# Experts stage of a fused network: logits of the next chunk inside a tile, and routing steps on VectorE two groups earlier

**Profiler page.** One profiled execution on the slowest core, in us unless ns is written; L12 is line 12 of the kernel. 1 busy time (PEld: TensorE's weight loads), 2 busy tenths in 40 slices (PEclk: granted clock), 3 DMA queues, 4 the chain that ended last, 5 costly groups with the idle time before them and its releaser, 6 DMA issues.

```text
span 1293.9 us, 18688 instructions
## 1 busy us (share of the span) xinstructions
PE 1030.7 (80%) x5218; PEld 775.8 (60%) x5218; DVE 882.2 (68%) x2410; ACT 509.1 (39%) x1097; POOL 458.7 (35%) x502
## 2 busy tenths in 40 slices
PE   1448763838878989899989996759989979999995
PEld 1325532515567878766666664438878856657664
DVE  5778948578969898756366535868888856546633
ACT  2224363214335555633333223425555553242330
POOL 3514551303657777700000004746777740000000
PEclk9757976657979999999999997979999989999998
DMA  6000000000000000000000000000000000000002
GB/s 201 0 1 1 0 1 0 1 0 0 1 0 2 0 0 1 1 1 1 1 1 1 1 1 1 0 0 1 1 0 0 1 1 1 1 1 1 1 1 65
DMA packets 6316, 9.33 MB, mean 7 GB/s; under 512 B 624, under 2 KB 4720, under 8 KB 6000
## 3 DMA queue, kind: packets, MB, share of 16 engines
q1 hardware_dynamic: 6256, 8.58, 2.1%
HBM read 6.48 MB, written 2.10 MB: 7 GB/s over the span
## 4 chain that ended last, share of the span: by engine, by line
PE 25%; issue 22%; DVE 4%; POOL 3%; ACT 2%; POOLq 0%; DVEq 0%; ACTq 0%
PE PS L733 8%; PE PS L862 5%; PE PS L828 4%; PE PS L792 1%; PE PS L854 1%; PE PS L816 1%; PE PS L817 1%; DVE acc L1620 1%; PE PS L715 1%; POOL X L507 1%; POOL xn L504 1%; POOL xn L501 1%; PE PS L837 1%; DVE gate_s L1592 0%; ACT prod L1128 0%
## 5 line engine op out<-in xcount | busy, mean ns | idle before, releaser
L1128 ACT ACTIVATE prod<-PS,gate_s 128x192 f32<-128x192 f32 x512 | 185.4, 417 | 141.5 <-PE PS L733 105.6
L733 PE MATMUL PS<-wqkv_h,xt_h 128*128 128x384 f32 x512 | 186.7, 365 | 29.8 <-ACT prod L1128 19.2
L733 PE MATMUL PS<-wqkv_h,xt_l 128*128 128x384 f32 x512 | 173.8, 339 | 0.0
L733 PE MATMUL PS<-wqkv_l,xt_h 128*128 128x384 f32 x512 | 173.7, 339 | 0.0
L1167 ACT ACTIVATE p_t<-PS 128x512 f32<-128x512 f32 (+3 forms) x160 | 83.7, 532 | 223.3 <-PE PS L819 132.7
L463 POOL TENSOR_TENSOR prod<-prod 128x384 f32<-128x384 f32 x128 | 129.5, 1012 | 81.3 <-ACT prod L1128 76.3
L1620 DVE SCALAR_TENSOR_TENSOR acc<-PS,gate_s,acc 128x192 f32<-128x192 f32 x384 | 140.2, 408 | 17.0 <-PE PS L733 14.2
L862 PEld LDWEIGHTS PS<-late,mx_s 128*128 128x128 f32 x1024 | 135.8, 197 | 25.2 <-issue 18.0
L828 PE MATMUL PS<-p_t,qkv 128*65 128x512 f32 (+3 forms) x320 | 146.1, 540 | 0.0
L1691 DVE TENSOR_TENSOR mx_s<-PS,att_t 128x512 f32<-128x512 f32 x128 | 86.7, 687 | 81.2 <-PE PS L854 69.5
L862 PE MATMUL PS<-late,mx_s 128*128 128x128 f32 x1024 | 139.5, 281 | 2.5 <-DVE X L1699 2.5
(11 more groups left out here) (263 smaller groups left out, 2012.9 us busy)
## 6 DMA issues: line engine op xcount, KB each, us to landing
out_dram<-X SPq DMA_DIRECT2D x1, 2048.0 KB, 8.7
raw<-wqkv_dram SPq DMA_DIRECT2D x1, 1536.0 KB, 6.7
late<-late_dram SPq DMA_DIRECT2D x1, 1088.0 KB, 8.8
raw<-split_dram SPq DMA_DIRECT2D x1, 896.0 KB, 9.3
early<-early_dram SPq DMA_DIRECT2D x1, 745.5 KB, 4.8
w_gx<-w_in_dram SPq DMA_DIRECT2D x8, 1.0 KB, 4.2
w_ga<-w_a_dram SPq DMA_DIRECT2D x8, 1.0 KB, 2.5
X<-x_dram SPq DMA_DIRECT2D x2, 0.5 KB, 9.5
```

The costliest lines, as they stand in the source:

```text
L733: last = nc.tensor.matmul(bank(4 + g % RING)[:, 0:2 * QKV], x_part[:, par, tok], w_part[:, cols], start=(m == 0), stop=(m == 2))
L1128: nc.scalar.activation(prod[:, t % 2, 2 * m + h, :], bank(4 + g % RING)[:, h * QKV:(h + 1) * QKV], ACT.Copy, scale=gate_s[:, par, t, e:e + ...
```

**Timings so far.**

- median of 3 runs: 1295.74 us (1294.86 to 1302.13)
- profiled execution, its own time: 1295.94 us
- its span: 1293.9 us
- TensorE matmul busy: 1030.7 us (80%)
- VectorE busy: 882.2 us (68%)
- ScalarE busy: 509.1 us (39%)
- GpSimd busy: 458.7 us (35%)
- mean granted TensorE clock: 0.898

**Reference program.**

```python
logits = _normalize(flat, -1) @ _normalize(sim_matrix, 0) - jax.nn.sigmoid(gates)
gated = jax.nn.relu(logits)
...
_, fb_idx = jax.lax.top_k(logits, MIN_EXPERTS)
...
rw = jax.nn.softmax(masked_logits, axis=-1)
q = jnp.einsum('bte,bted->btd', rw, jnp.einsum('btc,ecd->bted', hidden_states, q_proj))
k = jnp.einsum('bte,bted->btd', rw, jnp.einsum('btc,ecd->bted', hidden_states, k_proj))
v = jnp.einsum('bte,bted->btd', rw, jnp.einsum('btc,ecd->bted', hidden_states, v_proj))
```

**Patch.** The logits of the next chunk, which came between tile 0 and tile 1 of the projections, come inside tile 0, ahead of its sixth group (`g == 5`). The routing steps had one place each, after VectorE's groups 4 to 15 of a chunk (counted through its four tiles of four groups). Now the first nine stand one group earlier (3 to 11), the tenth too (12), and the last two stand two groups earlier (12 and 13), so that two steps share place 12 and nothing stands at 14 and 15.

```diff
-                def project(c, par, t):
+                def project(c, par, t, between=None):
 
                     tok = slice(t * P, (t + 1) * P)
                     for g in range(E // 2):
+                        if g == 5 and between:
+                            between(c + 1, 1 - par)
                         bank_left(c, t, g)
...
                     if ahead:
                         to_xt(c + 1, 1 - par)
-                    project(c, par, 0)
-                    if ahead:
-                        logits(c + 1, 1 - par)
+                    project(c, par, 0, logits if ahead else None)
                     project(c, par, 1)
...
                 ROUTE_STEPS = 12
+                ROUTE_PLACES = (3, 4, 5, 6, 7, 8, 9, 10, 11, 12, 12, 13)
...
                         def between(m):
                             if t == 0 and m == 0:
                                 low_part(c + 1, 1 - par)
-                            if t > 0:
-                                for step in range(ROUTE_STEPS):
-                                    if step * (CT - 1) * groups // ROUTE_STEPS == (t - 1) * groups + m:
-                                        route(c + 1, 1 - par, step)
+                            for step, place in enumerate(ROUTE_PLACES):
+                                if place == groups * t + m:
+                                    route(c + 1, 1 - par, step)
```

**After the run.** Change in run time: +2.7%.

The changed kernel takes 1332.69 us (median of 4 runs, 1325.21 to 1336.02) beside 1295.55 us of the kernel before: a ratio of 1.0269, 95% interval 1.0241 to 1.0297. It is 37 us slower.

A forecast was written before the change was run, and what follows sets the result against it. It took VectorE to set the pace: freed engines wait for it, the moved stall is a near draw, and filled short waits win 1.5 to 8 us, giving 1290 us, 1279 to 1300 in 8 cases of 10.

The forecast's parts named there:

- a possible gain of 21 us: Chunk ends of both expert stages: about 1.5 us of TensorE waits at each of 14, at most 21 us, giving 1274 us.
- a near draw: Tile 0, sixth group: a VectorE stall of about 1.7 us appears while the one of 1.65 us behind the logits goes.
- The routing work is only reordered on VectorE: Both expert stages: VectorE's routing work only changes order, so engines freed by an earlier gate then wait for VectorE.
- the sum: Timeline around tile 0's sixth group: logits end about 464.9, the group reaches VectorE about 465.8, needed near 464.1.
- 0.1 to 0.6 us per chunk are won: Tile 1: routing steps start earlier and fill short waits, 14 times, a gain of 1.5 to 8 us.
- The way to the other side: Strongest slower case: TensorE idles for the low part, paired steps starve banks, 0.6 us per chunk, 1304 us; slower 0.13.
- the ring: The ring of banks, claimed to be starved by two routing steps put together at one place; part of 0.6 us per chunk.

**Why the prediction was wrong.**

The forecast was 1290 us, no change or a small gain; the kernel took 1332.69 us, 37 us more than before. **The main cause is that the change makes TensorE stand still for 2.1 us at the chunk ends, behind most of which its clock falls to half (about 22 us by the medians); the second is that VectorE takes two routing steps in a row at one place, and takes longer over them (about 15 us).**

**TensorE's clock, about 22 us.** The change puts two routing steps behind one of VectorE's groups, so TensorE stands idle there for 2.1 us at a stretch (441.0 to 443.1 us in one chunk), beside 1.2 us before the change. Behind nine of the twelve such stretches of the profiled execution its granted clock reads 0.50 instead of 1.00 within 1.5 us, mostly for about 3.4 us. That half speed falls on the start of the next chunk, where VectorE waits for TensorE. With ten useless matmuls in the idle stretch, the clock stayed at 1.00 in all chunks but the first of each stage and the time fell from 1332.7 to 1315.3 us (ratios to the kernel before 1.0269 and 1.0147): 17.4 us. The two first chunks, where the clock still fell, lasted 26.12 and 24.53 us beside 22.95 us of the others; counted as the clock's too, which is an estimate, that is another 4.8 us. The two profiled executions alone give less than the medians, 10.0 us instead of 17.4 (spans of 1323.2 and 1313.2 us), because the changed kernel's is its fastest run, with the highest mean clock of the four (0.884 beside 0.874 and 0.875); by that sum the two causes weigh about the same in it (14.8 and 14.6 us). The Trainium skill, in the section "What this means for kernel authors" of "Trainium Architecture — The Big Picture", says "PE runs at 1.2 or 2.4 GHz depending on recent activity"; the trace agrees, the clock's rows are at 1.00 or 0.50 and at means of the two.

**Two steps at one place, about 15 us at full clock.** With no two steps at one place (the last two each moved one place back), the logits still inside tile 0 and the clock kept up by added matmuls, the kernel took 1294.8 us (ratio 0.9984, 0.9967 to 1.0001): the whole loss was gone. Against the changed kernel with added matmuls, a chunk lasted 21.91 us instead of 22.95, both at full clock: 1.04 us, in 14 chunks 14.6 us. VectorE's busy time in it was 19.39 us instead of 20.07, and the rest of the 1.04 us is waits that were not taken apart. The step that shows it is the multiply of step 10: it took 0.21 us before the change and 1.04 us after it, from 441.08 to 442.12 us, while GpSimd's addition ran from 441.05 to 442.04 us. Just ahead of it the second half of step 9 took 1.06 us, to 441.05, and the GpSimd operation that ran beside it ended at 440.97. With a group of VectorE between the two steps, step 10's multiply took 0.50 us. So in these rows each of VectorE's two small steps ends 0.08 us after the GpSimd addition that it meets, and the two in a row meet two additions in a row. The shared place alone does not fix the price: with the routing steps alone moved, one chunk lasted only 21.11 us at full clock; the two steps in a row took 0.95 and 1.04 us there as well, but two other steps took 0.27 and 0.23 us instead of 1.14 and 0.68 us. The Trainium skill, in the section "SBUF: two separate sides" of "SBUF — State Buffer", has the shared port of the two engines as an exclusive lock, held for a whole instruction; the rows agree in the times at which the operations end. That it is this lock was not tried by itself.

The steps of the prediction, one by one:

- *An earlier gate frees ScalarE and TensorE, but they will then wait for VectorE, so most of a possible gain of 21 us does not come.* Right. ScalarE's wait for the gates, 16.9 us per stage, vanished from the view of waits, and TensorE's wait for VectorE's sums grew from 11.3 to 26.6 us, with a longest of 2.4 us.
- *The logits inside tile 0 only move a stall of VectorE, a near draw.* Right at full clock: chunks with the logits in tile 0 and one step at each place last 21.88 us at a clock of 1.00, and 21.91 us before the change; the stall of about 1.7 us that was forecast in tile 0 measured 1.66 us. As a forecast of the time it failed: with the logits alone moved the kernel took 1326.3 us, since a wait of 0.57 us for the low part now follows the wait of 1.22 us at the chunk end, and the clock falls behind the two in each chunk. With TensorE kept busy in both waits it took 1304.8 us.
- *The routing work is only reordered on VectorE.* **Wrong; here the sum lacked a term.** Its work is the same, its time is not: 20.06 us of VectorE per chunk instead of 19.06. Some steps became longer (step 10's multiply from 0.21 to 1.04 us, step 7's scan from 0.56 to 1.15 us) and others shorter (step 6's first comparison from 1.07 to 0.40 us); only steps 9 and 10 were followed beside GpSimd's operations. The trace before the change already had step 10's multiply at 0.21 us and step 11's, of the same size, at 0.98 us.
- *TensorE's speed is a constant.* It was not said, but all durations of the sum were taken at a clock of 1.00, as the stage showed it before. **This is the step that failed most**: idle time of TensorE counted as free because VectorE sets the pace. The runs showed that it is not: with the idle stretch at the chunk ends filled by useless matmuls the clock stayed up and 17.4 us came back.
- *0.1 to 0.6 us per chunk are won because the steps fill short waits.* Not borne out: at full clock and with one step at each place the chunk is as long as before.
- *The way to the other side: the wait for the low part idles TensorE and the doubled place starves the ring, 0.6 us per chunk, 1304 us.* The right places, at too low a price: it counted the wait alone. A typical chunk became about 1.6 us longer, and one 4.5 us, because VectorE's steps took longer and idle time was followed by half speed.

The effects do not add: the steps alone cost 24 us and the logits alone 29 us (1321.1 and 1326.3 us beside 1297.0 us), the whole 37 us. Either half brought the clock down in most chunks by itself (a mean clock of 0.93 from one low part to the next), and with both it read the same 0.93 in most of them, which fits a loss that is paid about once; the overlap was not taken apart further.

**What to carry to other kernels.**

Where another engine sets the pace, TensorE's idle time still isn't free: before you gather work of that engine at one place, look at how long TensorE will stand still there, and at what clock it comes back. A dozen matmuls into a bank that nobody reads tell clock from wait in one run: if the granted clock stays up and the time falls with more work, it was the clock. When small steps of VectorE move, look at what GpSimd runs beside their new place, and don't put two of them in a row while it adds.

**What the runs showed of the hardware.**

- Idle stretches of the same length had different ends, so the length alone does not decide. In the changed kernel nine of twelve stretches of 2.10 to 2.12 us were followed by a clock of 0.50, and the three that ended at 396.72, 517.26 and 916.26 us were not. In the kernel with the steps alone 2.11 us were followed by it, and 2.12 us at the end of the first chunk and 1.91 us later were not.
- Shorter ones were enough in other places. With the logits alone moved, waits of 1.22 and 0.57 us with matmuls between them were followed by the low clock. With one step at each place 1.06 us before 422.93 us were, and 1.03 us before 469.85 us, with the same matmuls behind them, were not. Before the change the 1.2 us at the chunk ends never were. What decides was not separated.
- The low clock is not always short. In one chunk after the change it lasted from about 492 to 502 us, through the logits, although TensorE was busy for 9.4 of these 10 us, and that chunk took 26.4 us instead of 23.5. The four runs of the changed kernel spread over 11 us (1325.2 to 1336.0), the three slower ones at a lower mean clock; more such stretches would explain it, but only the fastest run has a trace.
